# Two layers of attention and mixture of experts: the operands of the first attention's Q, K and V projections

**Trace summary.** One profiled execution on the slowest core, in us unless ns is written; L12 is line 12 of the kernel. 1 busy time (PEld: TensorE's weight loads), 2 busy tenths in 40 slices (PEclk: granted clock), 3 DMA queues, 4 the chain that ended last, 5 costly groups with the idle time before them and its releaser, 6 DMA issues. The chain is left out here.

```text
span 2691.0 us, 56377 instructions
## 1 busy us (share of the span) xinstructions
PE 2485.5 (92%) x19976; PEld 1562.6 (58%) x19976; DVE 1902.5 (71%) x3690; ACT 1481.7 (55%) x2662; POOL 1002.1 (37%) x987
## 2 busy tenths in 40 slices
PE   6899999999999999999996999779999997999999
PEld 5577777677776777767773444352223234566665
DVE  4777867788577875778776666537899984865544
ACT  3466666666666666666674444323577775533332
POOL 1255545555445554554563666610011003410000
PEclk9899999999999999999997999875899998999999
DMA  3000000000000000000003644530000001522121
GB/s 110 1 11 8 12 8 2 12 8 11 9 1 12 7 12 3 7 12 7 11 2 122 132 127 126 100 108 4 1 25 21 6 1 36 154 93 68 60 69 50
DMA packets 51891, 105.64 MB, mean 39 GB/s; under 512 B 9288, under 2 KB 13512, under 8 KB 51592
## 3 DMA queue, kind: packets, MB, share of 16 engines
q1 hardware_dynamic: 50376, 100.96, 13.3%
q0 software_dynamic: 1216, 0.79, 0.1%
HBM read 94.84 MB, written 6.68 MB: 38 GB/s over the span
## 5 line engine op out<-in xcount | busy, mean ns | idle before, releaser
L539 POOL TENSOR_TENSOR a_p_lo<-a_p,a_p_hi 128x512 f16<-128x512 f32 (+3 forms) x640 | 649.9, 1022 | 660.3 <-ACT a_p_hi L693 657.4
L768 DVE TENSOR_TENSOR a_s<-a_ps_s,a_neg_rows 128x512 f32<-128x512 f32 (+3 forms) x640 | 386.8, 605 | 151.0 <-PE a_ps_s L613 101.1
L692 ACT ACTIVATE a_p<-a_s 128x512 f32<-128x512 f32 (+3 forms) x640 | 360.4, 563 | 209.7 <-DVE a_s L768 208.9
L626 PE MATMUL a_ps_z<-a_v_hi,a_p_hi 128*128 128x129 f16 x2176 | 398.6, 221 | 3.4 <-DVE a_zn L778 3.4
L628 PE MATMUL a_ps_z<-a_v_hi,a_p_lo 128*128 128x129 f16 x2176 | 397.3, 220 | 0.0
L627 PE MATMUL a_ps_z<-a_v_lo,a_p_hi 128*128 128x128 f16 x2176 | 396.7, 219 | 0.0
L1848 DVE TENSOR_REDUCE a_partial<-a_ps_m 128x1 f32<-128x512 f32 (+3 forms) x640 | 346.8, 604 | 41.2 <-PE a_ps_m L1772 20.0
L742 DVE TENSOR_REDUCE a_partial<-a_ps_aux 128x1 f32<-128x512 f32 (+3 forms) x640 | 361.0, 601 | 0.0
L1829 ACT ACTIVATE a_p<-a_ps_s 128x1024 f32<-128x1024 f32 (+3 forms) x320 | 267.9, 896 | 162.7 <-PE a_ps_s L1799 162.3
L693 ACT ACTIVATE a_p_hi<-a_s 128x512 f16<-128x512 f32 (+3 forms) x640 | 354.7, 554 | 0.0
L626 PEld LDWEIGHTS a_ps_z<-a_v_hi,a_p_hi 128*128 128x128 f16 x2176 | 212.5, 98 | 52.7 <-issue 17.5
(11 more groups left out here) (345 smaller groups left out, 5569.2 us busy)
## 6 DMA issues: line engine op xcount, KB each, us to landing
f_cw<-cw SPq DMA_DIRECT2D x160, 256.0 KB, 3.8
w_stage<-in_f_chunks SPq DMA_DIRECT2D x25, 384.0 KB, 3.3
wa_stage_odd<-in_w_odd SPq DMA_DIRECT2D x10, 640.0 KB, 3.8
f_experts<-in_f_experts SPq DMA_DIRECT2D x8, 512.0 KB, 9.2
f_cw<-cw SPq DMA_DIRECT2D x16, 224.0 KB, 3.1
wa_stage_even<-in_w_even SPq DMA_DIRECT2D x9, 384.0 KB, 3.0
set_wmod<-in_wmod SPq DMA_DIRECT2D x2, 1536.0 KB, 9.3
f_cw<-cw SPq DMA_DIRECT2D x16, 192.0 KB, 2.9
```

Source lines behind the costliest of these rows:

```text
L539: nc.gpsimd.tensor_tensor(p_lo[:, u % PR, c:QB], p32[:, u % EB, c:QB], p_hi[:, u % PR, c:QB], ALU.subtract).then_inc(p_lo_ready, 1)
L626: nc.tensor.matmul(z[:, 0:P + 1], p_hi[:, u % PR, q], v_hi[v][:, kt, 0:P + 1], start=(kt == 0 and t % 2 == 0), stop=False)
L692: nc.scalar.activation(p32[:, u % EB, c:QB], s32[:, u % SR, c:QB], ACT.Exp, scale=scale)
L768: nc.vector.tensor_tensor(s32[:, u % SR, c:QB], ps_s[:, u % SB, c:QB], neg_rows[:, h % 2, qb * QB + c:(qb + 1) * QB], ALU.add).then_inc(s_ ...
```

**Starting point.**

- median of 3 runs: 2692.18 us (2684.37 to 2694.2)
- profiled execution, its own time: 2692.7 us
- its span: 2691.0 us
- mean granted TensorE clock: 0.959
- PE busy: 2485.5 us (92%)
- DVE busy: 1902.5 us (71%)
- ACT busy: 1481.7 us (55%)
- POOL busy: 1002.1 us (37%)

**Computes.**

```python
h = _layernorm(x, axis=-1) * (1 + ca) + sa
q = jnp.einsum('bsd,hed->bhse', h, W_Q)      # k, v alike
scores = jnp.einsum('bhse,bhme->bhsm', q, k) / math.sqrt(128)
scores = jnp.where(causal, -1e9, scores)
z = jnp.einsum('bhsm,bhme->bhse', softmax(scores), v)
x = x + ga * jnp.einsum('bhse,hde->bsd', z, W_O)
...   # mixture of experts, then the second layer
```

**Patch.** h, the weights of Q, K and V and their parts become fp16. The weights are multiplied by 64 first: ScalarE does it within its copy to the hi part (`scale=W_SCALE`), GpSimd in a multiply of its own into a new tile `scaled`, from which the lo part is then made. The factor 1/64 is applied where the projections leave PSUM: ScalarE's copy to the hi part takes a scale, and VectorE's subtraction for the lo part becomes one `scalar_tensor_tensor`. The order in which the second attention lists its steps is in both kernels and is not touched. The core of the diff:

```diff
@@ Beside (runs next to the norm phase)
+        for to, w, factor in self.scales:
+            self.nc.gpsimd.tensor_scalar(to, w, factor, None, ALU.mult).then_inc(self.is_scaled, 1)
+        if self.scales:
+            pool.wait_ge(self.is_scaled, len(self.scales))
         for hi, _, w in self.splits:
             self.nc.gpsimd.tensor_copy(hi, w).then_inc(self.hi_ready, 1)
...
-            self.nc.gpsimd.tensor_tensor(lo, w, f32(hi), ALU.subtract)
+            self.nc.gpsimd.tensor_tensor(lo, w, leading(hi), ALU.subtract)
@@ Attention0Weights
-        self.qk_hi = [m.sb(f"wqk_hi{i}", [P, KC, 2, P], F32R) for i in range(2)]
-        self.qk_lo = [m.sb(f"wqk_lo{i}", [P, KC, 2, P], F32R) for i in range(2)]
-        self.v_hi, self.v_lo = m.sb("wv_hi", [P, KC, 2 * P], F32R), m.sb("wv_lo", [P, KC, 2 * P], F32R)
+        self.qk_hi = [m.sb(f"wqk_hi{i}", [P, KC, 2, P], F16) for i in range(2)]
+        self.qk_lo = [m.sb(f"wqk_lo{i}", [P, KC, 2, P], F16) for i in range(2)]
+        self.v_hi, self.v_lo = m.sb("wv_hi", [P, KC, 2 * P], F16), m.sb("wv_lo", [P, KC, 2 * P], F16)
+        self.scaled = m.sb("scaled", [P, 1024])
@@ attention0_phase, gpsimd, SPLIT
                     nc.gpsimd.tensor_tensor(wo_gated[:], w[:, -D:], gate64[:], ALU.mult).then_inc(gated, 1)
+                    wide = 1024 if parity else 512
+                    nc.gpsimd.tensor_scalar(scaled[:, 0:wide], w[:, 0:wide], W_SCALE, None, ALU.mult).then_inc(w_scaled, 1)
+                    pool.wait_ge(w_scaled, n + 1)
                     pool.wait_ge(w_hi_ready[parity], (2 + parity) * (i + j + 1 - parity))
-                    nc.gpsimd.tensor_tensor(wqk_lo[parity][:].rearrange("p k c n -> p (k c n)"), w[:, 0:512],
-                                            f32(wqk_hi[parity][:]).rearrange("p k c n -> p (k c n)"), ALU.subtract)
+                    nc.gpsimd.tensor_tensor(wqk_lo[parity][:].rearrange("p k c n -> p (k c n)"), scaled[:, 0:512],
+                                            wqk_hi[parity][:].rearrange("p k c n -> p (k c n)"), ALU.subtract)
...
@@ scalar, SPLIT, QK and V
-                    nc.scalar.activation(wqk_hi[parity][:].rearrange("p k c n -> p (k c n)"), w[:, 0:512], ACT.Copy).then_inc(w_hi_ready[parity], 1)
+                    nc.scalar.activation(wqk_hi[parity][:].rearrange("p k c n -> p (k c n)"), w[:, 0:512], ACT.Copy,
+                                         scale=W_SCALE).then_inc(w_hi_ready[parity], 1)
...
-                    nc.scalar.activation(out, ps_aux[:, n % AB], ACT.Copy).then_inc(aux_hi, 1)
+                    nc.scalar.activation(out, ps_aux[:, n % AB], ACT.Copy, scale=1.0 / W_SCALE).then_inc(aux_hi, 1)
...
@@ vector, QK (V alike)
-                    nc.vector.tensor_tensor(lo[:, h % 2, tok], ps_aux[:, n % AB], hi[:, h % 2, tok], ALU.subtract).then_inc(aux_free, 1)
+                    nc.vector.scalar_tensor_tensor(lo[:, h % 2, tok], ps_aux[:, n % AB], 1.0 / W_SCALE, hi[:, h % 2, tok],
+                                                   ALU.mult, ALU.subtract).then_inc(aux_free, 1)
@@ adaln_program, layer 0
-            h_hi = m.sb("h_hi", [P, KC, T], F32R)
-            h_lo = m.sb("h_lo", [P, KC, T], F32R)
+            h_hi = m.sb("h_hi", [P, KC, T], F16)
+            h_lo = m.sb("h_lo", [P, KC, T], F16)
```

More of the change, by code:

```diff
@@ L32, with leading @@
 LOWEST = -3e38
+W_SCALE = 64.0
 def f32(ap):
     return ap.bitcast(F32)
+def leading(ap):
+    return f32(ap) if ap.dtype == F32R else ap
 class Memory:
@@ L180, with __init__ @@
 class Beside:
-    def __init__(self, loads=(), gated=(), splits=()):
-        self.loads, self.gated, self.splits = loads, gated, splits
+    def __init__(self, loads=(), gated=(), splits=(), scales=()):
+        self.loads, self.gated, self.splits, self.scales = loads, gated, splits, scales
     def open(self, nc, m):
@@ L189, in open @@
         self.loaded, self.is_gated, self.hi_ready = m.sem("w_loaded"), m.sem("w_gated"), m.sem("w_hi_ready")
+        self.is_scaled = m.sem("w_scaled")
     def sync(self, sp):
@@ L255, in _ @@
                 nc.vector.tensor_tensor(h_lo[:, k, b * QB:(b + 1) * QB], h32[:, n % 2],
-                                        f32(h_hi[:, k, b * QB:(b + 1) * QB]), ALU.subtract).then_inc(lo_ready, 1)
+                                        leading(h_hi[:, k, b * QB:(b + 1) * QB]), ALU.subtract).then_inc(lo_ready, 1)
         @block.tensor
@@ L402, in beside @@
         v = [w[:].rearrange("p k n -> p (k n)") for w in (self.v_hi, self.v_lo)]
-        return Beside([(stage[:], w_odd[0])], splits=[(*qk, stage[:, 0:512]), (*v, stage[:, 512:1024])])
+        scaled = self.scaled
+        return Beside([(stage[:], w_odd[0])], scales=[(scaled[:], stage[:, 0:1024], W_SCALE)],
+                      splits=[(*qk, scaled[:, 0:512]), (*v, scaled[:, 512:1024])])
 def attention0_phase(nc, w, w_even, w_odd, x, h_hi, h_lo, ident_bf, ident_h, mask_q, mask_t, gate_row, stats):
@@ L421, in attention0_phase @@
         m = Memory(nc, ctx, "a0", reuse=True)
-        stage, wqk_hi, wqk_lo, wv_hi, wv_lo = w.stage, w.qk_hi, w.qk_lo, w.v_hi, w.v_lo
+        stage, wqk_hi, wqk_lo, wv_hi, wv_lo, scaled = w.stage, w.qk_hi, w.qk_lo, w.v_hi, w.v_lo, w.scaled
         wo_gated = m.sb("wo_gated", [P, D])
@@ L449, in attention0_phase @@
         w_loaded = [m.sem("w_loaded_even"), m.sem("w_loaded_odd")]
-        gated, w_ready = m.sem("gated"), m.sem("w_ready")
+        gated, w_ready, w_scaled = m.sem("gated"), m.sem("w_ready"), m.sem("w_scaled")
         w_hi_ready = [m.sem("w_hi_ready_even"), m.sem("w_hi_ready_odd")]
@@ L525, in step @@
                     nc.gpsimd.tensor_tensor(wo_gated[:], w[:, -D:], gate64[:], ALU.mult).then_inc(gated, 1)
+                    wide = 1024 if parity else 512
+                    nc.gpsimd.tensor_scalar(scaled[:, 0:wide], w[:, 0:wide], W_SCALE, None, ALU.mult).then_inc(w_scaled, 1)
+                    pool.wait_ge(w_scaled, n + 1)
                     pool.wait_ge(w_hi_ready[parity], (2 + parity) * (i + j + 1 - parity))
-                    nc.gpsimd.tensor_tensor(wqk_lo[parity][:].rearrange("p k c n -> p (k c n)"), w[:, 0:512],
-                                            f32(wqk_hi[parity][:]).rearrange("p k c n -> p (k c n)"), ALU.subtract)
+                    nc.gpsimd.tensor_tensor(wqk_lo[parity][:].rearrange("p k c n -> p (k c n)"), scaled[:, 0:512],
+                                            wqk_hi[parity][:].rearrange("p k c n -> p (k c n)"), ALU.subtract)
                     if parity:
-                        nc.gpsimd.tensor_tensor(wv_lo[:].rearrange("p k n -> p (k n)"), w[:, 512:1024],
-                                                f32(wv_hi[:]).rearrange("p k n -> p (k n)"), ALU.subtract)
+                        nc.gpsimd.tensor_tensor(wv_lo[:].rearrange("p k n -> p (k n)"), scaled[:, 512:1024],
+                                                wv_hi[:].rearrange("p k n -> p (k n)"), ALU.subtract)
                     nc.gpsimd.tensor_tensor(wo_lo[parity][:], wo_gated[:], wo_hi[parity][:], ALU.subtract).then_inc(w_ready, 1)
@@ L664, in step @@
                         act.wait_ge(aux_filled, place["V", 0, NT // 2 - 1] + 1)
-                    nc.scalar.activation(wqk_hi[parity][:].rearrange("p k c n -> p (k c n)"), w[:, 0:512], ACT.Copy).then_inc(w_hi_ready[parity], 1)
+                    nc.scalar.activation(wqk_hi[parity][:].rearrange("p k c n -> p (k c n)"), w[:, 0:512], ACT.Copy,
+                                         scale=W_SCALE).then_inc(w_hi_ready[parity], 1)
                     if parity:
-                        nc.scalar.activation(wv_hi[:].rearrange("p k n -> p (k n)"), w[:, 512:1024], ACT.Copy).then_inc(w_hi_ready[parity], 1)
+                        nc.scalar.activation(wv_hi[:].rearrange("p k n -> p (k n)"), w[:, 512:1024], ACT.Copy,
+                                             scale=W_SCALE).then_inc(w_hi_ready[parity], 1)
                     act.wait_ge(gated, at(place[s], "W") + 2)
@@ L680, in step @@
                     t = slice(2 * s[2], 2 * s[2] + 2)
-                    nc.scalar.activation(v_hi[EVEN][:, t, 0:P], src[:, :, 0], ACT.Copy)
+                    nc.scalar.activation(v_hi[EVEN][:, t, 0:P], src[:, :, 0], ACT.Copy, scale=1.0 / W_SCALE)
                     if s[2] == 0 and h >= 2:
                         act.wait_ge(v_copied, 2 * at(place["VCOPY", h - 1], "VC") + 2)
-                    nc.scalar.activation(v_hi[NEXT_ODD][:, t, 0:P], src[:, :, 1], ACT.Copy).then_inc(aux_hi, 1)
+                    nc.scalar.activation(v_hi[NEXT_ODD][:, t, 0:P], src[:, :, 1], ACT.Copy, scale=1.0 / W_SCALE).then_inc(aux_hi, 1)
                 elif kind == "EXP":
@@ L732, in step @@
                     t = slice(2 * s[2], 2 * s[2] + 2)
-                    nc.vector.tensor_tensor(v_lo[EVEN][:, t], src[:, :, 0], v_hi[EVEN][:, t, 0:P], ALU.subtract)
-                    nc.vector.tensor_tensor(v_lo[NEXT_ODD][:, t], src[:, :, 1], v_hi[NEXT_ODD][:, t, 0:P], ALU.subtract).then_inc(aux_free, 1)
```

(4 more changed lines are left out.)

**Forecast.** The prediction took TensorE's matmul column time to bound the first attention. Savings of 9.2, 9.2 and 4 us, about 22, less 1 us given back by the GpSimd multiply: 2692 - 22 + 1 = 2671 us, range 2655 to 2684.

**Effect.** Faster: a run takes 0.81% less time than it did.

The changed kernel takes 2668.47 us (median of 5 runs, 2663.5 to 2673.3) against 2692.18 us before; the ratio is 0.9919 with a 95% interval of 0.9901 to 0.9937. So it is faster by 0.8%, about 24 us; the forecast was 2671 us.

A forecast was written before the change was run, and what follows sets the result against it.

The forecast's parts named there:

- What bounds the stage: First attention: TensorE busy 576.61 of 600 us, so its matmuls' column time sets the stage and shorter matmuls save time.
- The Q and K term: 512-column projection matmuls in the first attention: start spacing 0.228 to 0.216 us, 768 x 0.012 = 9.2 us saved.
- uncovered weight loads: Entering a projection behind a 128-column matmul leaves the 32-bit weight load uncovered: estimated at 4 us in all.
- The V term: 256-column projection matmuls in the first attention: start spacing 0.120 to 0.108 us, 768 x 0.012 = 9.2 us saved.
- The GpSimd multiply: One added per head, at most 1.3 or 2.6 us each, 31 us over 16 heads; 0 to 2 us reach TensorE.
- the lead of four units: First attention: each probability block is ready four units before it is consumed, hiding all but 0 to 2 us.
- The strongest rival: Multiply delays the probabilities' low parts past four units; all 31 us land on TensorE, 2701 us; chance of slower 0.05.
- The 1/64 factor: Where projections leave PSUM: the scaling rides on existing instructions at their old price.

**Why the prediction was right, and where its terms were off.**

The main cause of the measured outcome, 24 us less, is that TensorE starts the projection matmuls of the first attention closer together with fp16 operands than with 32-bit ones, in a stage that TensorE's own work paces. From start to start it is 0.216 instead of 0.231 us at 512 columns and 0.109 instead of 0.120 us at 256 (medians at full clock), over 768 matmuls of each kind. With the operands back in 32 bit and everything else of the change kept, the kernel took 2695.09 us; the kernel before took 2692.18 and the changed one 2668.47. With V's operands alone back in 32 bit, V's matmuls started every 0.120 us and those of Q and K in the same kernel every 0.216 us, so it is the type of the operands and not another place of the tiles in memory, which the first of these two runs could not tell apart. Which of a matmul's two operands makes the difference, the loaded weights or the ones that stream past them, no run separates. The page TensorE: Matmul & The Clock Gate of the Trainium skill, section Back-to-back issue gap, gives an isolated matmul N / 2.4 + 2.5 ns, 216 ns at 512 columns and 109 ns at 256; the fp16 steps of this trace agree with both. The 131 ns that the same section has as sustained at 512 columns is not what these streams show: they stay at 216.

Point by point:

- **What bounds the stage.** The prediction took the first attention as paced by TensorE, so that a shorter matmul is worth its saving. That held: TensorE is busy 576 of 600 us on both sides and does 1.6% more matmuls in them (5703 against 5613). Shorter gaps at the projections gave 23.1 us, longer waits took 3.6 us, smaller differences gave 1.6 us, and the stage came out 21.1 us shorter.
- **The Q and K term** (9.2 us, and 4 us for uncovered weight loads of Q, K and V together) was too small. Measured it is 14.7 us in the loop of heads. Before the change the starts are 0.231 us apart over the loop and not the 0.228 us of the one burst that was read, which makes 768 x 0.015 = 11.5 us where 9.2 us stood. A step of six matmuls behind a 128-column matmul went from 1.50 to 1.35 us, behind a 512-column one from 1.61 to 1.51: six shorter spacings are 0.09 us, so about 0.06 us more is gained where the matmul in front was short, and next to nothing where it was long. With 0.05 us at V's short entries and 60 + 28 such entries in the loop that is about 5 us, an estimate, near the 4 us for which the prediction gave no row. The weight load took 0.200 us on average in 32 bit and 0.102 us in fp16, which fits an uncovered load as the reason, but no run changed it alone.
- **The V term** (9.2 us, with a share of the 4 us) was about right: 8.4 us in the loop. With V alone put back to 32 bit the gaps at V grew by 8.5 us and the loop of heads took 7.4 us more.
- **The GpSimd multiply** (0 to 2 us of at most 31 forecast to reach TensorE) was too small. It took 2.77 us at 1024 wide and 1.49 us at 512, above the bound of 2.6 and 1.3 from a 512-wide pass that was no multiply by a constant. It gave back 3.6 us, and by another way than the lead of four units: behind the narrow SPLIT (the step that makes the weight parts of a head) GpSimd's backlog now runs while VectorE makes z_lo, the low part of the attention's result, which takes 1.36 instead of 0.68 us, and TensorE waits 0.51 us more, seven times. With the multiply and the factor left out these waits vanished, and the loop of heads took 7.3 us less, 3.7 of them there. The kernel before already had such a meeting, behind its wide SPLIT (z_lo 1.64 us), which a reading of its trace could have shown. The page SBUF — State Buffer of the Trainium skill, section Who interferes with whom, says that a VectorE instruction with two SBUF inputs contends with a GpSimd instruction that reads SBUF; z_lo has two such inputs, the low part of the probabilities on GpSimd reads SBUF, and the trace agrees.
- **The strongest rival**, that the multiply delays the low parts past their lead, was real but not reached: SPLIT holds them up for 4.4 us without a multiply and for 6.5 us with one, which is covered. With a second multiply (9.5 us) TensorE waited 2.2 us per wide SPLIT, and the kernel took 2694.5 us, as slow as before. The margin was smaller than the prediction's 5% chance for it suggests.
- **The 1/64 factor** rode at the old price, as forecast: VectorE's subtraction of a Q or K block took 0.690 us before and after, ScalarE's copy 0.594 us.

The two terms that were too small stand on opposite sides: 14.7 + 8.4 us in the loop and 1.8 us ahead of it make 24.9 us at the projections where 22 were forecast, and the multiply gave back 3.6 us where 1 was. That they nearly cancel, and that the sum came out closer (2671 for 2668) than its parts, is luck. Left open is the share of the clock in the differences of a few us: the profiles of the six kernels differ by up to 7 us in the second attention, which no edit touched.

**What to carry to other kernels.**

Where TensorE paces a stage, price an operand type by the spacing of matmul starts in that stage, averaged over many steps and with the steps behind short matmuls taken apart; a single burst misjudged 15 ns as 12. Work that is added to an idle-looking helper engine is free only up to the lead of what queues behind it, and only if it doesn't move that backlog onto an instruction that slows down beside it, as z_lo does here (0.68 to 1.36 us): look at where the backlog ends, not at the busy share. The trace of the kernel before can show such a meeting at another place already. When a difference is as small as the spread of the runs, align the two traces matmul by matmul and compare the stage.

**What the runs showed of the hardware that had not been expected.**

- The 32-bit operands cost TensorE 15 ns per matmul at 512 columns and 11 ns at 256: twice the columns did not cost twice as much.
- GpSimd's multiply of fp32 by a constant took 2.77 us for 128x1024, more than two 512-wide subtractions of two tensors (1.16 us each).
- VectorE's z_lo doubled, 0.68 to 1.36 us, beside a busy GpSimd (1.64 us at another place of the kernel before), while its subtraction from PSUM (one input in SBUF) stayed at 0.68 us.
- A wait of 2.05 us of TensorE was followed by 3.4 us at a mean granted clock of 0.53. Six of eight such waits had a slow stretch behind them, and each of those cost more than its own length.
